# The normalised feed-forward input of a two-layer transformer block: 24 VectorE operations moved from the attention stage to the projection stage

**Profile.** How to read it: one execution, slowest core, us unless ns; L and a number is a source line. 1 busy time by engine, 2 the same in 40 slices (tenths; PEclk the granted TensorE clock), 3 DMA queues, 4 the chain that set the end, 5 groups by cost and what they waited for, 6 DMA issues and landing times.

```text
span 1895.1 us, 31369 instructions; the slowest of 8 cores (1891.8 to 1895.1 us)
## 1 busy us (share of the span) xinstructions
PE 1695.5 (89%) x9872; PEld 788.1 (42%) x10064; DVE 965.7 (51%) x1803; ACT 779.7 (41%) x1431; POOL 173.1 (9%) x243
## 2 busy tenths in 40 slices
PE   6989778677998999899989998999889989999995
PEld 2434333243443444344434444444344434444442
DVE  1455564686346832683257227822682458343243
ACT  2445445465334623462345234523462346331211
POOL 3321111111000000000000000000000000000000
PEclk9999899899999999999999999999999999999998
DMA  9920000321663466467545753475346834679992
GB/s 160 167 46 23 11 23 1 79 46 24 110 116 59 82 123 113 85 109 133 101 85 107 128 92 80 90 132 95 80 90 112 141 73 82 115 142 169 159 162 66
DMA packets 40172, 180.57 MB, mean 95 GB/s; under 512 B 4176, under 2 KB 12624, under 8 KB 27344
## 3 DMA queue, kind: packets, MB, share of 16 engines
q0 software_dynamic: 28656, 157.30, 48.4%
q1 hardware_dynamic: 11360, 21.26, 3.5%
HBM read 323.25 MB, written 12.58 MB: 177 GB/s over the span
## 4 chain that ended last, share of the span: by engine, by line
PE 71%; DVE 13%; issue 7%; ACT 6%; DMA 1%; DVEq 1%; ACTq 0%; POOL 0%; POOLq 0%
PE pR L631 31%; PE pR L648 11%; PE pR L448 9%; PE pS L499 6%; ACT P L754 3%; DVE NM L931 3%; PE pR L530 3%; PE pR L617 3%; PE pR L582 2%; PE pS L469 2%; DVE P L945 2%; PE pS L471 1%; DVE PT L953 1%; DMA XT<-xT 1%; PE pO L604 1%
## 5 line engine op out<-in xcount | busy, mean ns | idle before, releaser
L631 PE MATMUL pR<-HN,WA 128*128 128x512 bf16 (+1 forms) x2701 | 612.9, 379 | 3.9 <-ACT GT L779 0.9
L631 PEld LDWEIGHTS pR<-HN,WA 128*128 128x128 bf16 (+1 forms) x2752 | 269.7, 99 | 323.9 <-issue 4.6
L648 PE MATMUL pR<-WA 128*128 128x512 bf16 (+1 forms) x1330 | 366.6, 384 | 9.9 <-issue 6.5
L995 DVE SCALAR_TENSOR_TENSOR WA<-pR,VEC,GT 128x512 bf16<-128x512 f32 (+1 forms) x176 | 132.0, 750 | 385.3 <-PE pR L631 353.7
L779 ACT ACTIVATE GT<-pR,VEC 128x512 bf16<-128x512 f32 (+1 forms) x176 | 120.9, 687 | 483.6 <-PE pR L631 478.5
L448 PE MATMUL pR<-XT,WA 128*128 128x512 bf16 x992 | 251.4, 402 | 24.8 <-DMA XT<-xT 17.3
L754 ACT ACTIVATE P<-pS,NM 128x640 bf16<-128x640 f32 (+4 forms) x256 | 184.0, 723 | 185.5 <-DVE NM L931 132.3
L648 PEld LDWEIGHTS pR<-WA 128*128 128x128 bf16 (+1 forms) x1408 | 121.3, 98 | 161.8 <-issue 47.9
L931 DVE TENSOR_REDUCE NM<-pS 128x1 f32<-128x640 f32 (+4 forms) x256 | 177.0, 733 | 16.6 <-PE pS L570 16.1
L448 PEld LDWEIGHTS pR<-XT,WA 128*128 128x128 bf16 x1024 | 98.6, 102 | 148.1 <-issue 50.9
L582 PE MATMUL pR<-EYE,P 128*128 128x128 bf16 x1120 | 104.6, 219 | 61.7 <-DVE PT L953 40.0
(11 more groups left out here) (87 smaller groups left out, 1569.5 us busy)
## 6 DMA issues: line engine op xcount, KB each, us to landing
WA<-w_i POOLq DMA_DIRECT2D x80, 1024.0 KB, 9.1
WA<-w_i POOLq DMA_DIRECT2D x64, 704.0 KB, 7.5
outT<-SB SPq DMA_DIRECT2D x32, 256.0 KB, 6.4
WA<-wa POOLq DMA_DIRECT2D x7, 1024.0 KB, 46.3
WQKV<-wqkv_i POOLq DMA_DIRECT2D x6, 1024.0 KB, 47.6
WA<-w_i POOLq DMA_DIRECT2D x8, 768.0 KB, 7.8
TAB<-rope SPq DMA_DIRECT2D x8, 512.0 KB, 4.5
x1h<-XT SPq DMA_DIRECT2D x4, 1024.0 KB, 5.0
```

Source lines behind the costliest of these rows:

```text
L631: ins = e.matmul(bank[0:wd, :], self.slot(i)[:, w0 + 128 * j:w0 + 128 * j + wd], self.HN[:, BT * j:BT * (j + 1)], start=(j == 0), stop=(j ...
L648: ins = e.matmul(self.ring[r], self.slot(i)[0:kk, 128 * pc:128 * (pc + 1)], self.hg(pc)[0:kk, :], start=(pc == 0), stop=(pc == NPC - 1))
L995: e.scalar_tensor_tensor(self.hg(c)[0:wd, :], self.ring[self.RB[p]][0:wd, :], self.vec(n // NB, O_B1A + c)[0:wd, :], self.GT[0:wd, g0:g0 + ...
```

**Timings so far.**

- time, median of 3: 1898.6 us (1897.03 to 1947.4)
- profiled execution: 1896.93 us, span of the slowest core 1895.1 us
- TensorE matmul busy: 1695.5 us (89%)
- VectorE busy: 965.7 us (51%)
- ScalarE busy: 779.7 us (41%)
- chain that ended last: TensorE 71%, VectorE 13%, issue 7%, ScalarE 6%

**Reference program.**

```python
qkv = shift_token(x) @ wqkv
q, k = l2norm(q) * qs, l2norm(k) * ksc          # per head of 64
q, k = rotary_xpos(q, k)
x = x + local_attention(q, k, v) @ wo           # 8 heads, window 512, looks one window back
h = shift_token(x)
h = (h - mu) / jnp.sqrt(var + 1e-05) * lg + lb  # the normalised input
h = h @ w1 + b1
a, g = jnp.split(h, 2, axis=-1)
x = x + (a * gelu(g)) @ w2 + b2                 # hidden width 2730
```

**Modification.** In the six steps that have an `n + 2`, the 24 `hn` pieces of step n+1 no longer stand between the attention units of step n+2. They are woven evenly into the list of the projections of step n+2 with the `w2` matmuls among them (88 pieces), from 15% to 95% of that list. Nothing else in the list moves; in the two other steps the `hn` pieces stay where they were.

```diff
         w2 = w2_pieces(n)
         if n + 2 < NSTEP:
-            o += w2[:11] + weave(qkv_pieces(n + 2), w2[11:55])
-            o += attn_pieces(n + 2, w2[55:], hn[n + 1], w1[n + 1][:1])
+            q = weave(qkv_pieces(n + 2), w2[11:55])
+            o += w2[:11] + weave(q, hn[n + 1], 0.15, 0.95)
+            o += attn_pieces(n + 2, w2[55:], then=w1[n + 1][:1])
         else:
```

**After the run.** Run time went up by 1.0%.

The changed kernel takes 1916.89 us (1915.95 to 1918.19); the kernel before took 1898.53 us beside it. The ratio is 1.010, with a 95% interval of 1.008 to 1.012: about 18 us slower, where 8 us faster was forecast. In some executions of these kernels the cores of one die or both ran slower at a lower granted clock; the ratios and intervals leave those out, the medians of the experiments do not.

What follows compares the result with a forecast made beforehand. The prediction took TensorE as the bound in the projections and each unit's loop through ScalarE's exponential as what paces the attention. It summed 1898.6 - 15 + 7 to about 1890.5 us, range 1880 to 1902.

Steps and rivals of the forecast that it cites:

- busy shares mislead in the attention: Attention stage: VectorE busy 40.70 of 51.80 us, yet the operations lie in a gap spent waiting for ScalarE.
- The forecast of 15 us (2.5 us a stage): Attention: time saved by taking the operations out, estimated 2.5 us a stage, 15 us over six stages.
- each collision of an eviction with two operations: Attention: an eviction in the operations' gap makes a unit 4.26 us, 0.59 more; three such units a stage.
- three delays of 0.41 us: Projections: operations ahead of such an eviction or the last normalisations delay TensorE, about 1.2 us a stage.
- 7 us were forecast: Projections: the loss from three delays a stage, about 1.2 us a stage, summed over six stages.
- the strongest way to slower: Projections: operations precede normalisations chunk after chunk; 4.5 us lost against 2.5 saved a stage, times six: 1910.6 us.

**Why the prediction was wrong.**

It argued that the operations cost little in the attention, that they would cost still less in the projections, and that about 8 us would be gained. 18 us were lost. The main cause is six of the 24 operations, which the even spread put on VectorE right ahead of two evictions a stage (an eviction adds a finished product of the second feed-forward matmul to the activations and frees its bank, for which TensorE's next product of the projections, the value product, waits): with only these six moved the kernel took 1.0090 times the time of before, against 1.010 for the whole change.

**Right: busy shares mislead in the attention.** VectorE was busy for 40.70 of 51.80 us in one such stage, but each unit is a loop through ScalarE's exponential, and the operations lay in the wait for it: where they stood, VectorE now waits 0.85 us a unit for ScalarE. Taking all 24 out of six stages gained 6.0 us of a core's time, not the some 60 us that they keep VectorE busy; taking out only six gained 4.6 us of it. The forecast of 15 us (2.5 us a stage) was still too high by 9 us: it took each collision of an eviction with two operations as 0.59 us to be had. In one stage with full windows, the units behind two of the evictions still take 4.15 and 4.09 us instead of 3.67 us, now because the row minimum waits 0.39 and 0.33 us for TensorE's scores. Another engine stood close behind.

**Right in mechanism, wrong in size: the evictions.** The prediction named the spot, an operation right ahead of an eviction that frees the bank of the next value product, or of the last normalisations, and charged three delays of 0.41 us, 1.2 us a stage. The even spread puts not one but three operations there, both times. They take 1.45 us to go through, and only 0.52 us of idle time was there to take them, so the eviction came 0.85 us later. TensorE's two waits grew from 2.1 to 3.7 us a stage, and the wait for the rotation of q and k at the end of the projections from 2.4 to 2.8 us: 2.0 us a stage, 12 us over the six, where 7 us were forecast. Which pieces of the new list stand between an eviction and what precedes it can be read from the list itself; that was not done.

**Missed: the clock, about half of what the projections lost.** The sum priced a wait of the bound engine by its length alone and put nothing for what follows it. Behind the two waits for evictions TensorE's clock stayed at the upper level in the kernel before (waits of 1.00 to 1.21 us on core 0); behind the waits of 1.7 to 2.3 us in the changed kernel it fell to 1.2 GHz in 9 of 12 places on that core, and each fall cost about 1.7 us: the same projection stage with the same waits took 43.8 us on a core where the clock stayed up and 47.1 us on one where it fell twice. With six matmuls put into each wait, which nothing reads and which do not let the value product start sooner, the falls behind these waits were gone, and the kernel took 1904.13 us instead of 1916.89. On core 0 the projections lost 25.7 us in all; 14.3 us of that went with the filled waits, and the other 11.4 us are about what the longer waits come to. On core 6, which had fewer falls, it was 6.8 us of 20.3; the kernel's time is that of its slowest core. The trace of before already held the price: behind its wait of 2.0 to 2.4 us for the rotation, the clock fell in four of the six stages on core 0.

**The main cause, by place and not by load.** With only six of the 24 operations moved, three ahead of each of the two evictions, the kernel took 1.0090 times the time of before (1.0068 to 1.0112), nearly the 1.010 of the whole change. With the six of the change that stood there put a few pieces earlier, ahead of the normalisation before the eviction, and the other 18 spread as in the change, it took 0.9982 times the time of before (0.9965 to 0.9998), although VectorE was as busy in the projections as in the change (177.7 us against 178.5 on core 0). So the strongest way to slower that the prediction gave, operations ahead of the normalisations in chunk after chunk for 1910.6 us, is not what happened: with all 24 operations in the projections but none of them between a normalisation and one of the two evictions, these stages took only 2.5 us more than before.

**What stays open.** Why one wait of 1.7 to 2.3 us is followed by a fall and another of the same length is not: of the 12 waits of the changed kernel between 5 and 9 have one behind them, depending on the core, and in one stage a wait of 2.20 us had none while a later one of 1.71 us had. And the gain of the version with the six moved away, 0.2%, is near the edge of its interval.

**What to carry to other kernels.**

An engine's idle share in a stage doesn't say that work may be put anywhere in it: in a queue that runs in order, look at which instruction on that engine is next awaited by the bound engine, and keep the stretch in front of that one clear; the idle time to fill is the one in which the engine itself waits for a third. When small pieces are spread evenly by count, print the merged list and look at what lands ahead of each eviction. And where TensorE is the bound, price a longer wait twice: by its length, and by what the clock does behind it, which the trace of before may already show behind another wait.

**What the runs showed of the hardware.**

Waits 0.7 to 0.9 us longer, 1.71 us and more where they had been 1.00 to 1.21, cost up to 1.7 us each in what followed: behind one of them a stretch of 3.4 us ran at about half the clock (0.53 granted), with three matmuls of 128x512 in 1.49 us instead of 0.81. Six matmuls whose result nobody reads, 1.47 us of TensorE work in a wait of about 2 us, kept the clock at 1.00 there and took the kernel from 1916.89 to 1904.13 us. The Trainium skill (TensorE: Matmul & The Clock Gate, "What's actually happening") says that TensorE's activity gate has only a half and a full setting and follows how busy the array has been; the trace agrees on the two levels (0.53 over a slice that a fall nearly fills, 1.00 behind the filled waits), and the filled waits agree that it is TensorE's own idling that brings the clock down. In the attention a fall cost less: a full-window attention stage of the changed kernel with a fall inside it took 64.4 us on core 0, and the same stage 63.5 us with the six operations moved away, where no fall began inside it.
